# Expert tiles through transposing DMAs, in straight code, at 128 slots an expert

### What does this kernel compute?

```python
probs = jax.nn.softmax(flat @ gate_w.T, axis=-1)
weights, idx = jax.lax.top_k(probs, TOPK)          # 2 of 8 experts
weights = weights / jnp.sum(weights, axis=-1, keepdims=True)
h1 = jnp.einsum('nd,ehd->neh', flat, w1)           # hidden size 256
h3 = jnp.einsum('nd,ehd->neh', flat, w3)
y = jnp.einsum('neh,edh->ned', silu(h1) * h3, w2)
out = jnp.einsum('ned,ne->nd', y, combine)
...
x = x + 0.5 * ffn(layernorm(x))
x = x + attn(layernorm(x))
x = x + 0.5 * ffn(layernorm(x))
```

### What does the change do?

Routed tiles are cut in two halves of 128 slots, each with an expert of its own, so an expert's share is rounded up to 128 rows: the tiles become 28 and 24. A DMA that transposes loads a tile of 256 rows x 256 columns (high and low fp16 halves) straight from DRAM into its place in SBUF, six buffers deep; the transposes on TensorE and the copies on ScalarE are gone for routed tiles. Up products of a tile run as 24 matmuls of 128 columns instead of 12 of 256. The tiles are written out without loops on every engine, and the weight columns are loaded 20 or so registers at a time ahead of the tiles. The first step's scatters are let go in twos at a slightly other pace, and the last gathers wait for three dense units more, their adds for one more.

```diff
+SUB = SLOTS // 2
-NT = tuple((2 * n * P + E * (SLOTS - 1)) // SLOTS for n in RT)
+NSUB = tuple((2 * n * P + E * (SUB - 1)) // SUB for n in RT)
+NT = tuple(-(-n // 2) for n in NSUB)
+D_XT = 6
+COLUMNS = 40
...
-        xt = part_of(2, [2, SLOTS])
-        xg = part_of(D_IO, [2, 2 * D])
+        xd = part_of(2, [2, SLOTS])
+        xt = part_of(D_XT, [2, SLOTS])
...
-            def load(s, q, j):
-                i = 4 * j + q
-                if not isinstance(j, int) or j > 0:
-                    hold(sp, t_ready, T_TILE[s] + i - D_IO + 1)
-                sp.dma_start(xg[:, q], sorted_x[s].rearrange("(t u p) d -> p t u d", p=P, u=2)
-                             [:, bass.ds(i, 1)].rearrange("p a u d -> p (a u) d")).then_inc(xg_loaded[q], 16)
+            def load(s, i):
+                x, uses = x_place(s, i)
+                k = Y_TILE[s] + i
+                if k >= D_XT:
+                    sp.wait_ge(h3_ready, done(tile_unit(k - D_XT)))
+                sp.dma_start_transpose(xt[:, x], sorted_x[s][i * SLOTS:(i + 1) * SLOTS, :])\
+                    .then_inc(xt_loaded[x], 16)
...
             def first_pace(n):
-                if n >= 12:
-                    pool.wait_ge(hi_done, done(3 * ((n - 12) // 4), D_H))
+                if n >= FREE and n % 2 == 0:
+                    pool.wait_ge(hi_done, done((n - FREE) * 14 // 18, D_H))
...
-                pool.wait_ge(y_added, done(Y_DENSE[2] + 13 * t // 10, D_Y))
+                pool.wait_ge(y_added, done(Y_DENSE[2] + 3 + 13 * t // 10, D_Y))
...
             def experts(s, beside=None, dense_next=False):          # ScalarE
-                        y_copy(s, u, j)
-                        hidden(U_TILE[s] + i, (u + LAG) % 4)
-                            x_copy(s, i + 1, u)
-                        hidden_high(U_TILE[s] + i, (u + LAG) % 4)
+                for i in range(NT[s]):
+                    n = U_TILE[s] + i + LAG
+                    y_copy(s, i)
+                    if i + LAG < NT[s] or dense_next:
+                        hidden(n)
+                        if i + LAG == NT[s] - 1 and dense_next:
+                            block_copy(2, 0)
+                        hidden_high(n)
...
-            def x_parts(s, i, q, j):
-                        last = t_.transpose(t_bank[:, c0:c0 + P], xg[:, q, u, h * D:(h + 1) * D],
-                                            ident_h[:, :])
...
+            def tile_up(s, i, between=None):
+                n = U_TILE[s] + i
+                x, uses = x_place(s, i)
+                pe.wait_ge(xt_loaded[x], 16 * (uses + 1))
+                for ready, read, b0, wh, wl in (...):
+                    pe.wait_ge(read, freed(n))
+                    for u in range(2):
+                        for c in range(2):
+                            cols = bass.ds(columns[2 * i + u] + c * P, P)
+                            s0 = c * SLOTS + u * SUB
+                            toks = slice(u * SUB, (u + 1) * SUB)
+                            last = split_product(bank[:, b0 + n % 2, s0:s0 + SUB], wh[:, cols], wl[:, cols],
+                                                 xt[:, x, 0, toks], xt[:, x, 1, toks])
+                    last.then_inc(ready, 1)
...
+            pe.wait_ge(tiles_done, 1)
+            for k in range(0, COLUMNS, COLUMNS // 2):
+                weight_columns(0, k, k + COLUMNS // 2)
```

More of the change, by code:

```diff
@@ L63 @@
 BLOCKS = tuple(n // 2 for n in DT)
-NT = tuple((2 * n * P + E * (SLOTS - 1)) // SLOTS for n in RT)
-LOOPS = tuple((n - LAG) // 4 for n in NT)
-assert all(n == 4 * l + LAG for n, l in zip(NT, LOOPS))
+NSUB = tuple((2 * n * P + E * (SUB - 1)) // SUB for n in RT)
+NT = tuple(-(-n // 2) for n in NSUB)
 NTMAX = max(NT)
 RTMAX = max(RT)
-ETILES = RTMAX * P // SLOTS
+ESUBS = RTMAX * P // SUB
 U_DENSE = (0, E * BLOCKS[0] + NT[0], E * (BLOCKS[0] + BLOCKS[1]) + sum(NT))
 U_TILE = tuple(U_DENSE[s] + E * BLOCKS[s] for s in range(2))
-T_DENSE = (0, BLOCKS[0] + NT[0], BLOCKS[0] + BLOCKS[1] + sum(NT))
-T_TILE = tuple(T_DENSE[s] + BLOCKS[s] for s in range(2))
+T_DENSE = (0, BLOCKS[0], BLOCKS[0] + BLOCKS[1])
 Y_TILE = (0, NT[0])
 Y_DENSE = (0, E * BLOCKS[0], E * (BLOCKS[0] + BLOCKS[1]))
-Q_DENSE = (0, 0, (E * BLOCKS[1] + NT[1]) % 4)
 C0 = (0, 0, DT[1])
-assert U_TILE[0] % 4 == 0
+assert not any(n % 4 for n in U_DENSE + U_TILE + Y_TILE)
 D_H = 2
@@ L165, in build_macaron @@
         chosen = sb("chosen", [P, RTMAX + 1, E], BF16)
[L166 to L167 removed]
+        over = sb("over", [P, E, ESUBS], F32)
+        nsubs = sb("nsubs", [P, E], F32)
         shares = sb("shares", [P, E, E], F32)
         start = sb("start", [P, E], F32)
[L170 to L172 removed]
+        passed = sb("passed", [P, 2 * NTMAX, E - 1], F32)
+        expert = sb("expert", [P, 2 * NTMAX], F32)
+        woffset = sb("woffset", [P, 2, 2 * NTMAX], I32)
         place = sb("place", [P, RTMAX, E], F32)
@@ L282, in build_macaron @@
         scattered = [sem("scattered0"), sem("scattered1")]
-        xg_loaded = [sem(f"xg_loaded{k}") for k in range(D_IO)]
+        xt_loaded = [sem(f"xt_loaded{k}") for k in range(D_XT)]
         y_stored = [sem(f"y_stored{k}") for k in range(D_IO)]
@@ L354, in m0_use, with y_place, x_place, block_par @@
             return M0_ATT + 6 * g - 6 + which + (2 if which == 3 else 0)
[L357 to L386, removed]
+        def y_place(s, i):
+            k = Y_TILE[s] + i
+            return k % D_IO, k // D_IO
+        def x_place(s, i):
+            k = Y_TILE[s] + i
+            return k % D_XT, k // D_XT
+        def block_par(p, m):
+            return (T_DENSE[p] + m) % 2
+        def block_end(k):
+            p = max(p for p in range(3) if T_DENSE[p] <= k)
+            return U_DENSE[p] + E * (k - T_DENSE[p]) + E - 1
+        def tile_unit(k):
+            s = 1 if k >= Y_TILE[1] else 0
+            return U_TILE[s] + k - Y_TILE[s]
         def add_units(i, q):
@@ L512, in experts @@
                 sp.wait_ge(scattered[s], 16 * 2 * RT[s])
[L513 to L527, removed]
+                for i in range(D_XT):
+                    load(s, i)
+                for i in range(NT[s]):
+                    if i + D_XT < NT[s]:
+                        load(s, i + D_XT)
+                    if i >= LAG:
+                        store(s, i - LAG)
+                    if s == 0 and i == NT[0] - LAG - 1:
                         keep_products(0, 0)
-                    if s == 0 and q == 2:
+                    if s == 0 and i == NT[0] - LAG:
                         sp.wait_ge(consts, CONSTS)
@@ L532, in experts @@
                             stack(0, 0, half)
-                for q in range(LAG):
-                    store(s, q, LOOPS[s])
+                for i in range(NT[s] - LAG, NT[s]):
+                    store(s, i)
             experts(0)
@@ L668, in gather @@
                 if t == 0 and 0 in ks:
-                    for q in range(D_IO):
-                        pool.wait_ge(y_stored[q], 16 + 16 * io_all(s, q))
+                    for y in range(D_IO):
+                        pool.wait_ge(y_stored[y], 16 + 16 * (sum(NT[:s + 1]) // D_IO))
                 before_this = RT[0] * s + t - D_YG
@@ L794, in hidden, with block_copy @@
-            def hidden(n, q):
+            def block_copy(p, m):
+                k = T_DENSE[p] + m
+                act.wait_ge(t_ready, done(k))
+                if k >= 2:
+                    act.wait_ge(h3_ready, done(block_end(k - 2)))
+                s_.activation(xd[:, block_par(p, m)].rearrange("p a b -> p (a b)"), t_bank, ACT.Copy)\
+                    .then_inc(t_copied, 1)
+            def hidden(n):
                 act.wait_ge(h1_ready, done(n))
                 act.wait_ge(prod_done, freed(n))
-                s_.activation(silu[:, q % D_H], bank[:, B_H1 + q % 2, :], ACT.Silu, scale=1.0 / WSCALE)\
+                s_.activation(silu[:, n % D_H], bank[:, B_H1 + n % 2, :], ACT.Silu, scale=1.0 / WSCALE)\
@@ L811, in y_copy, with first_units @@
+            def y_copy(s, i):
+                y, uses = y_place(s, i)
+                n = U_TILE[s] + i
+                act.wait_ge(y_ready, done(n, D_HID))
+                act.wait_ge(y_stored[y], 16 + 16 * uses)
+                s_.activation(yb[:, y].rearrange("p a b -> p (a b)"), y_half(n), ACT.Copy)\
                     .then_inc(y_copied, 1)
-            def tile_start(s):
+            def first_units(n):
                 for i in range(LAG):
[L815 to L818, removed]
+                    hidden(n + i)
+                    hidden_high(n + i)
@@ L841, in experts @@
                     if beside:
-                        beside(NT[s] + q)
+                        beside(i + LAG)
             def dense(p, beside=None):
@@ L847, in dense @@
                     for e in range(E):
-                        x, later = divmod(e + LAG, E)
-                        if not (final and x):
-                            n, q = U_DENSE[p] + E * m + e + LAG, q_dense(p, e + LAG)
-                            hidden(n, q)
```

(161 more changed lines are left out.)

116 lines of the change are left out of this document (44 added, 72 removed).

### Where does the old version spend its time?

The page is one execution under the profiler, slowest core; times in us unless marked ns, Lnnn a source line. Parts: engine busy times, 40 slices in busy tenths (PEclk is TensorE's granted clock), DMA queues, the critical chain, the costliest instruction groups (busy, mean ns, idle before and its releaser), DMA issues.

```text
span 739.0 us, 19685 instructions
## 1 busy us (share of the span) xinstructions
PE 586.3 (79%) x7038; PEld 442.9 (60%) x7039; DVE 514.2 (70%) x1214; ACT 389.8 (53%) x681; POOL 235.3 (32%) x269
## 2 busy tenths in 40 slices
PE   1444979898896688998988996777877988978775
PEld 1433867777873355555655664443766877966654
DVE  6783777755577478888989787552658655667777
ACT  3721445677772255655656563355535777733332
POOL 7336656700012423343333001556210000044452
PEclk9986999999999599999999999996989999998998
DMA  8701111233333213622021110111010333211221
GB/s 276 244 20 42 38 33 44 60 101 99 99 98 110 64 48 111 194 58 89 16 90 50 45 52 29 36 37 40 17 43 23 95 101 92 66 30 51 55 59 53
DMA packets 71857, 53.69 MB, mean 73 GB/s; under 512 B 7136, under 2 KB 66272, under 8 KB 71776
## 3 DMA queue, kind: packets, MB, share of 16 engines
q1 hardware_dynamic: 66144, 41.05, 18.4%
q0 software_dynamic: 5632, 11.55, 5.3%
HBM read 25.17 MB, written 27.26 MB: 71 GB/s over the span
## 4 chain that ended last, share of the span: by engine, by line
PE 36%; DVE 18%; issue 6%; ACT 3%; another core or an unknown queue 1%; DVEq 0%; ACTq 0%
DVE negmax L1289 9%; PE bank L1504 5%; PE bank L1502 4%; PE bank L1503 4%; PE bank L1750 4%; PE bank L1740 3%; PE bank L1621 2%; PE bank L1762 2%; PE bank L1791 2%; PE bank L1768 2%; PE bank L1622 2%; PE bank L1623 2%; DVE X L1184 2%; DVE pt L1176 2%; PE bank L1806 1%
## 5 line engine op out<-in xcount | busy, mean ns | idle before, releaser
L922 ACT ACTIVATE pt<-bank 128x768 f32<-128x768 f32 x128 | 103.7, 810 | 124.5 <-PE bank L1768 109.9
L675 POOL DMA_INDIRECT yg<-sorted_y,row x88 | 86.0, 977 | 224.2 <-DVE X L1199 105.6
L1289 DVE TENSOR_REDUCE negmax<-bank 128x6 f32<-128x768 f32 x128 | 121.2, 953 | 48.1 <-PE bank L1750 34.6
L804 ACT ACTIVATE pt<-pt 128x512 f16<-128x512 f32 x138 | 86.9, 630 | 124.6 <-DVE pt L1176 119.8
L1176 DVE SCALAR_TENSOR_TENSOR pt<-bank,pt 128x512 f32<-128x512 f32 x138 | 95.0, 689 | 77.5 <-PE bank L1504 44.4
L1621 PE MATMUL bank<-w2h,pt 128*128 128x128 f16 (+1 forms) x552 | 105.6, 225 | 44.2 <-DVE X L1199 22.0
L1168 DVE TENSOR_TENSOR pt<-pt 128x512 f16<-128x512 f32 x138 | 95.5, 692 | 45.3 <-ACT pt L804 42.6
L661 POOL DMA_INDIRECT sorted_x<-xs,row x88 | 89.9, 1022 | 76.6 <-DVE row L1136 25.1
L1623 PE MATMUL bank<-w2h,pt 128*128 128x128 f16 (+1 forms) x552 | 104.2, 224 | 0.1
L1622 PE MATMUL bank<-w2l,pt 128*128 128x128 f16 (+1 forms) x552 | 104.3, 224 | 0.0
L798 ACT ACTIVATE pt<-bank 128x512 f32<-128x512 f32 x138 | 81.2, 588 | 42.4 <-PE bank L1504 34.9
(11 more groups left out here) (166 smaller groups left out, 1208.3 us busy)
## 6 DMA issues: line engine op xcount, KB each, us to landing
pt<-sorted_x SPq DMA_DIRECT2D x58, 128.0 KB, 2.1
sorted_y<-yb SPq DMA_DIRECT2D x58, 128.0 KB, 1.9
zc<-qk_rows SPq DMA_DIRECT2D x96, 64.0 KB
qk_rows<-qksplit SPq DMA_DIRECT2D x8, 512.0 KB, 2.7
sorted_x<-zeros SPq DMA_DIRECT2D x1, 3968.0 KB, 18.5
sorted_x<-zeros SPq DMA_DIRECT2D x1, 3456.0 KB
X<-x_in SPq DMA_DIRECT2D x8, 256.0 KB, 5.4
zc<-w_up SPq DMA_DIRECT2D x8, 256.0 KB, 6.2
```

The lines of the kernel that those rows point to most:

```text
L804: s_.activation(hidh[:, q], prod[:, q % D_H], ACT.Copy).then_inc(hi_done, 1)
L922: s_.activation(pt[:, hg, (u % 2) * 768:(u % 2 + 1) * 768].rearrange("p (a n) -> p a n", a=2), bank[:, B_ST:B_ST + 2, 0:384], ACT.Exp, sca ...
L1289: v_.tensor_reduce(negmax[:, q % 2, k], bank[:, b0:b0 + 2, 0:384].rearrange("p a (s k) -> p a s k", k=P), AX.X, ALU.max, negate=True).then ...
```

### What were the times without the change?

| what | before |
|---|---|
| median of runs | 738.82 us |
| the profiled execution's own time, and its span | 740.73 us, 739.0 us |
| busy: PE, DVE, ACT, POOL | 586.3, 514.2, 389.8, 235.3 us |
| chain that ended last: PE, DVE, issue, ACT | 36%, 18%, 6%, 3% of the span |
| PE in the window 170 to 200 us (tiles of the first step, looped) | 26.78 of 30.00 us, clock 1.00 |
| transposes of tiles on TensorE, and their PSUM copies by ScalarE | 232 of 128x128, and 0.60 us each copy |
| load of a tile's rows by DMA: size, issue to landing | 128.0 KB, 2.1 us |
| store of a tile's result: size, issue to landing | 128.0 KB, 1.9 us |
| time that SyncE spends to issue one of these | about 0.38 us |
| matmuls of 256 columns in a row (TensorE, full clock) | 0.11 us from one to the next |

### What did the forecast say?

It took the 2.20 us ring of ScalarE and VectorE to pace written-out tiles. Savings of 11, 13 and 2 us, less 3 us for registers, gathers and code, made 23 us: 716 us, 8 times in 10 between 698 and 746.

### What happened to the run time?

Slower: a run takes 0.58% more time than it did.

The kernel after takes 741.76 us (737.62 to 744.69) against 737.87 us for the kernel before in the same comparison: a ratio of 1.0058, 95% interval 1.0044 to 1.0073. The change made it slower by about 0.6%, 4 us, though it has six tiles fewer.

What follows compares the result with a forecast made beforehand.

Steps and rivals of the forecast that it cites:

- The step that failed: Routed tiles' up products on TensorE: 128-column matmuls 0.05 us apart, so 24 cost nothing; about 2.0 us a tile.
- The step on the ring: Written-out routed tiles: ScalarE's high half, result copy and silu and VectorE's product pace them at 2.20 us, not TensorE.
- The price for straight code: 32 tiles leaving the loops: 2.30 us a tile allowed with pauses, each saving 0.34 us, 11 us in all.
- The rest of the sum: Whole kernel: 11 us from loops, 13 from fewer tiles, perhaps 2 from stage starts, 3 taken back; 23 us saved.
- 24 us for tiles: Both tile stages: 11 us from 32 tiles leaving the loops and 13 us from six tiles fewer at 2.2 us.
- the starts of the stages: Starts of both tile stages, where transposes and copies delay dense units: perhaps 2 us saved.
- The rival named: Loads of all 52 tiles: transposing DMA needs 3.2 us each, 52 us more, about 768 us; slower by over 1%: 0.23.

Runs made afterwards that it cites:

- the split alone: Kernel before with up products as 24 matmuls of 128 columns and column registers for each half, same value, 24 address instructions a tile: 807.04 us, ratio 1.097.

### Why was the prediction wrong?

It forecast 716 us, a gain of 23 us; the time is 741.76 us, 0.6% above the kernel before: inside the range given (698 to 746), but on the other side, and within 1%, which was given a chance of 0.10.

The main cause of the measured outcome is TensorE's instruction queue. Giving each half of a tile its own expert doubles the register instructions that form weight addresses, from 12 to 24 a tile. The queue starts one about every 0.113 us, so with two waits for semaphores they alone take 2.9 us (an estimate from the trace), longer than the 2.0 us of the matmuls that they run beside, and a tile takes 3.1 us instead of 2.2. With the columns made constants, so that these instructions and the loads of their registers vanish and the matmuls and transposing DMAs stay, the kernel took 698.21 us and a tile 2.20 us; with 24 register instructions a tile that no tile's matmul uses put back, it took 740.38 us and a tile 3.1 us. The price of the register instructions is thus about 42 to 44 us, and it eats the whole gain.

- The step that failed: "cutting the up products into 24 costs nothing; TensorE then needs about 2.0 us a tile". It counted matmuls alone and put the queue's own instructions at nothing. It took the spacing of 128-column matmuls, 0.05 us, from the down products of the kernel before. There the queue had a lead: the matmuls of 256 columns just ahead lie 0.11 us apart, and the four address instructions of a tile's down products had started by 171.66 us, before the first of the down matmuls at 171.69 us (rows of TensorE's queue, starts to a tenth of a us):

```profile
L1621 PEldq FUSED_REGOPS  x2: 37/44/51, 171.3 to 171.5; - x2
L1622 PEldq ALU_OP  x2: 32/32/32, 171.4 to 171.7; - x2
```

After the change no such stretch is left in a tile: matmuls keep 0.055 us within a group of three, but the next group starts 0.11 to 0.12 us later, and a tile needs 3.1 us. The matmuls themselves are not at fault: with constant columns they run 0.055 us apart from group to group. The Trainium skill, "TensorE: Matmul & The Clock Gate", section "Wait — 56ns, not 53.3ns?", gives a measured 55 to 56 ns between matmuls of 128 columns at the higher clock, and the trace agrees with its 0.055 us. The Trainium skill, "Advanced Engine Details and Errata", section "Sequencer Loop", has control instructions executed by the sequencer's own code while "Other engine instructions can be read & queued". The runs agree as far as 12 and 16 register instructions a tile, which left it at 2.20 us beside the matmuls; with 24 the control instructions take longer than the matmuls queued meanwhile.
- The step on the ring was right in size but not for the kernel after, where TensorE paces the tile: it said that ScalarE's and VectorE's ring of 2.20 us, and not TensorE, paces tiles written out, and with constant columns the tile is at 2.20 us. The price for straight code, 2.30 us a tile with pauses, was then a little high.
- The rest of the sum was right in kind and somewhat low. With the address instructions gone the rest of the change is worth about 37 us (698.21 against 735.42 us in that comparison), where 23 us were forecast; part of it is the register work that the kernel before also has, since with one column for both halves, 12 address instructions, it is 32 us (703.34 us). In that kernel the two stages of tiles are 15.4 us (first store to attention's first score maximum) and 14.2 us (first to last store) shorter than before, 29.6 us where the forecast had 24 us for tiles. The 2 us that it gave the starts of the stages were too little for the second one, which gave 5.3 us even in the kernel after.
- The rival named, a transposing DMA that takes 3.2 us a tile, did not occur. SyncE's issue did grow from 0.38 to 1.20 us and the landing from 2.1 to 2.7 us, but with plain loads in their place the kernel took 740.99 us, the same within the noise. The tile came out at about the price that the rival put on it, 1.0 us above 2.2, for another reason; it is luck that the time fell inside the range.
- The forecast weighed only one way to the other side. The program's own text had the second: a column register for each half, used in a loop over halves, doubles the distinct addresses, and that can be counted before any run; their pace of 0.113 us stands in the trace of the kernel before.

Shown by runs: that the register instructions cause the 3.1 us, that neither the matmuls' size nor register-addressed weights nor the DMA does. Read from the traces: their pace of about 0.113 us. Not settled: what in the queue sets this pace, and at which count between 16 and 24 a tile it begins to show.

### What carries over to other kernels?

Count what an engine's queue has to run besides the work itself, and compare it with the work instead of adding it: with short matmuls (0.055 us) two register instructions for every three matmuls, 0.113 us each, took a tile from 2.2 to 3.1 us, while 16 for 36 matmuls left it at 2.20 us. A spacing of instructions holds only for the stretch in which it was read; behind long instructions a queue is ahead, and the same short ones without that lead may run at the queue's pace. When a cut makes work finer, look for what is paid for each piece: addresses, waits, issues.

### What was not expected of the hardware?

- Register instructions on TensorE's queue cost time by themselves: 24 a tile whose results no tile's matmul uses made a tile 0.9 us longer (2.20 to 3.1 us), yet 12 and 16 a tile made it no longer than 2.20 us. Their records last 32 to 46 ns (median), but in a row they start about 0.113 us apart, with one matmul between or with two.
- In hardware loops the loss was larger: with the split alone put into the kernel before, which also loads twice the column registers, a round of four tiles went from 10.55 to 16.36 us, and the wait at its start from 1.41 to above 4.5 us. The two loads of eight registers each held TensorE's queue for 0.60 and 0.81 us, where the kernel before has one of 0.60 us.
- The issue of a transposing DMA of a tile held SyncE for 1.20 us against 0.38 us for a plain one before, as its timeline in the kernel after shows:

```profile
163.50 1.20 SPq L451 DMA_TRANSPOSE pt<-sorted_x  x1
```
